# A megakernel's first attention: expert copies moved on ScalarE, statistics moved on VectorE

### What does this kernel compute?

```
query, keys, values = h @ Wq + bq, h @ Wk + bk, h @ Wv + bv
query_weight = softmax((query @ Wqa + bqa) / sqrt(d))
pooled_query = cumsum(query_weight * query) / scaling
mixed_keys   = pooled_query * keys
keys_weight  = softmax((mixed_keys @ Wka + bka) / sqrt(d))
pooled_keys  = cumsum(keys_weight * mixed_keys) / scaling
x = x + pooled_keys * values
```

### Which lines change?

On ScalarE, the copies of an expert's high parts leave their place ahead of the exponentials: those of expert 0 are made before the first step, those of expert n + 1 at the end of step n. On VectorE, the weights of the mixed keys (w2) are taken before the statistics of a later group (in the last step, before the norm), which were ahead of them; the queries' weights (wq) stay last. Nothing else is changed, and the same instructions are executed.

```diff
@@ ScalarE, attn0.step
-                    for k in (0, 1):
-                        high, low = slice(2 * k * H1, (2 * k + 1) * H1), slice((2 * k + 1) * H1, (2 * k + 2) * H1)
-                        one = bass.ds(n, 1)
-                        A(experts[:, one, high], experts_raw[:, one, low], ACT.Copy).then_inc(s_w12h, 1)
                     if second:
                         softmax_exp(n - 1, "d2", "e2", 1 - p)
                     softmax_exp(n, "d1", "e1", p)
...
                         ahead0(n + 1, 1 - p)
                     elif not norm:
                         take_xT(GROUPS, 0)
+                    if norm:
+                        expert_high(n + 1)
+
+                def expert_high(e):
+                    for k in (0, 1):
+                        high, low = slice(2 * k * H1, (2 * k + 1) * H1), slice((2 * k + 1) * H1, (2 * k + 2) * H1)
+                        A(experts[:, bass.ds(e, 1), high], experts_raw[:, bass.ds(e, 1), low], ACT.Copy).then_inc(s_w12h, 1)
...
                 act.wait_ge(s_raw2, 16)
+                expert_high(0)
                 attn_groups(act, step, finish)
@@ VectorE, attn0.step
                     all_of(maximum(one, n, p, "l1", "d1"))
+                    if second:
+                        all_of(weights(two, n - 1, 1 - p, "e2", "mixt", "w2"))
                     if norm:
                         first = isinstance(n, int) and n == GROUPS - 2
                         all_of(stats(Chain(dve, r0["chain"], GROUPS * K0C), GROUPS, 0, 0) if first else two_norms_head(n + 2, p))
                     else:
                         norm_of(GROUPS, 0, 0)
-                    if second:
-                        all_of(weights(two, n - 1, 1 - p, "e2", "mixt", "w2"))
                     all_of(weights(one, n, p, "e1", "qt", "wq"))
```

### Where does the old version spend its time?

The page is one execution under the profiler, slowest core; times in us unless marked ns, Lnnn a source line. Parts: engine busy times, 40 slices in busy tenths (PEclk is TensorE's granted clock), DMA queues, the critical chain, the costliest instruction groups (busy, mean ns, idle before and its releaser), DMA issues.

```text
span 1218.0 us, 17008 instructions
## 1 busy us (share of the span) xinstructions
PE 1006.4 (83%) x4796; PEld 794.2 (65%) x4796; DVE 823.1 (68%) x2552; ACT 648.5 (53%) x1287; POOL 637.3 (52%) x599
## 2 busy tenths in 40 slices
PE   4999999978879999998665599997388863999980
PEld 3878887766757888886444477775256652777770
DVE  6777777656577777776544477765488843777774
ACT  4656555675545655554110376665366611676763
POOL 1665666632226666665477266656016664466661
PEclk9999999998899999999555699998699975999995
DMA  9960000000000000000011667662311115667637
GB/s 325 413 246 0 0 0 0 1 1 0 2 0 1 1 0 0 0 0 1 25 49 52 222 237 244 226 211 78 105 36 36 37 40 205 204 220 251 227 116 220
DMA packets 44918, 122.79 MB, mean 101 GB/s; under 512 B 8240, under 2 KB 21168, under 8 KB 38960
## 3 DMA queue, kind: packets, MB, share of 16 engines
q1 hardware_dynamic: 34864, 101.24, 23.2%
q0 software_dynamic: 9984, 20.73, 5.4%
HBM read 31.25 MB, written 42.27 MB: 60 GB/s over the span
## 4 chain that ended last, share of the span: by engine, by line
PE 43%; POOL 16%; DVE 12%; issue 11%; DMA 10%; ACT 7%; POOLq 0%; DVEq 0%; SPq 0%; ACTq 0%
PE bank L794 9%; PE bank L796 8%; PE bank L795 8%; DMA y_rows<-ysb,to_row 8%; POOL slot_rows L495 6%; POOL y_rows L515 6%; PE bank L800 4%; POOL lo L464 4%; PE bank L857 2%; DVE lo L1751 2%; DMA y_pairs<-y_rows 1%; PE bank L1040 1%; PE bank L1135 1%; PE bank L1144 1%; DVE ysb L1720 1%
## 5 line engine op out<-in xcount | busy, mean ns | idle before, releaser
L464 POOL TENSOR_TENSOR lo<-work,hi 128x512 fp32r<-128x512 f32 (+1 forms) x176 | 227.5, 1293 | 176.2 <-ACT hi L597 176.1
L515 POOL DMA_INDIRECT y_rows<-ysb,to_row x184 | 186.6, 1014 | 159.9 <-DVE ysb L1720 116.0
L597 ACT ACTIVATE hi<-work 128x512 fp32r<-128x512 f32 (+1 forms) x176 | 111.0, 630 | 101.2 <-DVE work L1416 100.7
L495 POOL DMA_INDIRECT slot_rows<-row,pos x128 | 125.0, 976 | 61.2 <-issue 34.9
L1406 DVE TENSOR_TENSOR work<-work,bank 128x512 f32<-128x512 f32 (+1 forms) x176 | 120.4, 684 | 53.2 <-ACT work L603 46.8
L794 PE MATMUL bank<-xh,w_high 128*128 128x512 f32 (+1 forms) x352 | 141.3, 401 | 2.2 <-ACT work L603 1.5
L1751 DVE TENSOR_TENSOR lo<-work,hi 128x512 fp32r<-128x512 f32 x184 | 126.8, 691 | 21.2 <-ACT hi L672 17.6
L796 PE MATMUL bank<-xh,w_low 128*128 128x512 f32 (+1 forms) x352 | 139.3, 396 | 0.0
L795 PE MATMUL bank<-xl,w_high 128*128 128x512 f32 (+1 forms) x352 | 139.0, 395 | 0.0
L670 ACT ACTIVATE work<-bank,staged 128x512 f32<-128x512 f32 x184 | 129.8, 706 | 8.4 <-PE bank L796 8.1
L1416 DVE TENSOR_TENSOR work<-work,bank 128x512 f32<-128x512 f32 (+1 forms) x176 | 120.4, 684 | 12.8 <-DVE work L1406 2.1
(11 more groups left out here) (223 smaller groups left out, 2331.5 us busy)
## 6 DMA issues: line engine op xcount, KB each, us to landing
staged<-experts SPq DMA_DIRECT2D x46, 1028.0 KB, 5.0
slot_rows<-row SPq DMA_DIRECT2D x1, 19008.0 KB, 51.8
xg<-slot_rows SPq DMA_DIRECT2D x46, 264.0 KB, 4.0
y_pairs<-y_rows SPq DMA_DIRECT2D x16, 512.0 KB, 5.0
experts_raw<-w_all SPq DMA_DIRECT2D x2, 2048.0 KB, 14.0
y_rows<-ysb,to_row POOLq DMA_INDIRECT x184, 2.4
w_raw<-w_all SPq DMA_DIRECT2D x4, 520.0 KB, 7.8
slot_rows<-row,pos POOLq DMA_INDIRECT x128, 2.3
```

What stands on the lines that cost most here:

```text
L464: nc.gpsimd.tensor_tensor(lo[0:M, n, :], work[0:M, 1, n, :], hi[0:M, n, :].bitcast(F32), ALU.subtract).then_inc(s_ul, 1)
L495: nc.gpsimd.indirect_dma_start(to, bass.IndirectOffsetOnAxis(pos[:, q % ROW_RING, j, k:k + 1], 0), row[:, q % ROW_RING, j, :], None).then_ ...
L515: nc.gpsimd.indirect_dma_start(y_rows[:], bass.IndirectOffsetOnAxis(to_row[:, t % 4, b:b + 1], 0), ysb[:, t % 2, b, :], None).then_inc(m_s ...
L597: A(hi[0:M, n, :], work[0:M, 1, n, :], ACT.Copy).then_inc(s_uh, 1)
```

### How long did it take before?

| what | before |
|---|---|
| time, median of 3 runs (lowest to highest) | 1220.85 us (1220.45 to 1224.01) |
| the profiled execution: its own time, its span | 1219.86 us, 1218.0 us |
| mean granted TensorE clock of the span | 0.895 of full speed |
| busy share of the span: TensorE, VectorE, ScalarE, GpSimd | 83%, 68%, 53%, 52% |
| starts of the two expert copies on ScalarE (L709), one pair for each step | 246.39, 257.88, 269.55, 282.87, 296.21, 307.85, 320.94, 332.52 us |
| TensorE's wait for VectorE's weights (L1070 behind L1465), 243 to 345 us | 14.1 us in 7 waits, the longest 2.3 us |
| the norm on VectorE in the last step (L1236), at 335.87 us | 3.02 us |

### What did the forecast say?

The prediction saw a loop through three engines, each at times waited for. Middle steps 4.5 us and clock 1.5 us, less 0.4 and 0.9 us, gave 4.7 us faster: 1216.0 us, 8 in 10 between 1211.0 and 1219.8.

### Did it help?

Faster: a run takes 1.1% less time than it did.

| what | after |
|---|---|
| time, median (lowest to highest) | 1208.16 us (1205.89 to 1211.84); before, with these runs, 1222.43 us |
| ratio to before, 95% interval | 0.9891, 0.9864 to 0.9917: 13 us faster |
| the profiled execution: its own time, its span | 1205.89 us, 1204.1 us (13.9 us shorter) |
| mean granted TensorE clock of the span | 0.896 |

The forecast was 1216.0 us, in a range that began at 1211.0 us: the direction was right and the size too small, 4.7 us against some 13.

What follows compares the result with a forecast made beforehand.

Steps and rivals of the forecast that it cites:

- The path of a middle step: L0 attention, six middle steps: earlier w2 and query pooling, less a later X update, save 0.75 us each, 4.5 us.
- Both moves were said to act together: Step from 294 us: ScalarE's 1.14 us of expert copies and VectorE's statistics both make w2 late; the change removes both.
- The clock was given 1.5 us: Steps where the clock falls: more TensorE work lies on the path, so 1.5 us more is saved for three of them.
- The strongest way to no gain: TensorE's waits move without shortening, its clock falls in all steps: 5 us lost, about 1221 us; no separate chance given.
- The first step was to lose 0.4 us: First attention step: the first expert copy now stands before its queries, costing perhaps 0.4 us.
- The last step was to lose 0.9 us: Last attention step: norm behind w2, transposed by TensorE ahead of the keys' pooling, costing about 0.9 us.

### Why was the prediction right in direction and too small?

The change made the kernel 13 us faster (ratio 0.9891, 0.9864 to 0.9917). The main cause is that TensorE no longer waits 2.3 us in one piece for the mixed keys' weights in each step of the first attention; it waits 0.78 us there and 0.31 us for the queries' weights. That pays twice, in two parts of like size. Each step is shorter by the path itself, and TensorE's granted clock, which fell behind that wait in four of the six middle steps, stays at 1.00. From step 1 to step 7 the six middle steps took 76.2 us before and 64.8 us after, 11.4 us less. With the wait of the old order filled by unused matmuls they took 69.5 us: 6.7 us of the gain are the clock, the other 4.7 us the order. The whole stage became 12.4 us shorter; the first step gave 0.7 us of this and the last 0.3 us.

That TensorE's idle time brings the falls is shown. Whether its length in one piece counts or the sum of the waits in a step is not shown: the runs without falls in the middle steps had less of both (0.78 and 0.31 us after the change, 1.43 and 0.25 us with VectorE's order alone, 2.3 us before), and the run with the long wait had more of both.

- *The path of a middle step was to be 0.75 us shorter, 4.5 us in six steps.* Right. At full clock a step went from 11.65 to 10.8 us; 4.7 us in six steps, from 69.5 to 64.8 us. The chain was as forecast: the weights of the mixed keys (w2) directly behind the second maximum, the keys' pooling earlier, and the queries' weights as the new last wait (0.31 us).
- *Both moves were said to act together: the copies delay the exponentials, the statistics delay w2.* Right, and neither gives all of it alone. With the copies alone moved the kernel took 1221.2 us, ratio 1.0 (0.9983 to 1.0018). With VectorE's order alone a step at full clock took 11.39 us, with both 10.82 us.
- *The clock was given 1.5 us, as extra TensorE work on the path in three cold steps.* This is the term that failed: it measured 6.7 us. The forecast took the falls as given and asked what a shorter path saves within them. They were a result of the wait that the change removes: four of six steps, not three, took 13.1 to 13.3 us instead of 11.65 us. Filling that wait in the old order, with no earlier w2, brought the clock of the middle steps to 1.00 and the kernel to a ratio of 0.9939 (0.9917 to 0.9962). Making the wait 3.56 us long in the new order brought the falls back in five of the six steps of its one execution (windows from 0.72 to 0.93, steps of 14.2 to 15.6 us). VectorE's order alone, which leaves a wait of 1.43 us, was free of falls in the middle steps too: the kernel became 6.8 us faster, and in its trace 6.7 of the 8.1 us that the six steps lost are the clock.
- *The strongest way to no gain was that TensorE's waits are only moved and its clock falls in all steps.* It did not come: the waits were split and shortened, and the clock rose. Its price was too high as well: it counted three more cold steps, and only two of the six were not cold before.
- *The first step was to lose 0.4 us, since a copy stands before its queries.* The loss came: the step's copy of the keys follows the last copy of the stage ahead by 2.10 us instead of 1.72 us. What the forecast left out is that the copies also stood ahead of this step's exponentials: from its copy of the keys to that of step 1 it took 10.93 us before and 9.89 us after, and 10.13 us with the copies alone moved. Net, 0.7 us were won.
- *The last step was to lose 0.9 us, since its norm now stands behind the weights of the mixed keys.* TensorE's wait for that norm grew from 2.9 to 3.4 us, but from the last copy of the keys to the next feed-forward's first copy of weights the time went from 21.94 to 21.60 us. VectorE's order alone gives most of this, 21.70 us, and the copies alone give 21.93 us. The norm itself took 3.02 us ahead of the weights and 2.16 us behind them (3.02 us with the copies alone moved, 2.15 us with VectorE's order alone); why it became shorter was not tested.

The stage was forecast to become 4.7 us shorter and became 12.4 us shorter. Of the 7.7 us between, 5.2 us are the clock's term, 2.3 us the first and the last step together, and 0.2 us the path.

The split of the gain is that of single traces. The profiled executions of the changed kernel and of the kernel with the filled wait are the fastest of theirs (1205.89 us beside a median of 1208.16 us, 1209.18 us beside 1213.66 us); with VectorE's order alone the profiled one is the median. The medians bear the split out in rank: copies alone 0, filler alone 7.4 us, VectorE's order alone 6.8 us, both moves 13 us.

The Trainium skill, in TensorE: Matmul & The Clock Gate, section "Part 1: The HAM clock gate", says that "the default state is throttled, and activity releases the throttle"; the filler, which is activity alone, agrees with it (0.86 before, 1.00 with it, in the window from 268.5 us). The same page, in "HAM oscillation", describes a loop whose waits, for DMA there, let the clock fall in each turn; the trace of the kernel before shows that here, with waits for VectorE, in four of six steps.

### What carries over to other kernels?

Where a loop's windows show the clock below 1.00 and TensorE has one wait of some us per turn, price the wait twice: by the path, and by the slow steps that go with it (here some 1.7 us for each of the four); a few unused matmuls in the wait measure the second part alone. When an engine takes its tasks in program order, look for the task in front of the one that another engine waits for, on each engine of the chain; moving one of two such tasks may give nothing, as with the copies, which were worth 0 alone and 0.55 us a step with the other move.

### What was not expected of the hardware?

The clock fell behind some idle stretches of 2.3 us and not behind others of the same length, in one loop: the projection that follows took 1.92 us at 289.29 and 1.02 us at 302.49 us. Where the idle stretch was 1.43 us or shorter, no fall was seen in the middle steps; where it was 3.56 us, falls came in five of six. In the first step a wait of 2.55 us was followed by a fall in the kernel before and by none in the same step of the kernel with the filler, which that step does not hold. Unused matmuls made a kernel faster by 7.4 us though TensorE had more to do.
